# Row maxima flipped by VectorE in 32-column blocks, sent by two queues, and the first attention part in another order

## The chip, the cores and the metric

The kernel runs on the 8 cores of one Trainium2 chip. Each core gets 2 of the 16 sequences and works alone. The metric is the device time in microseconds of the slowest core.

## What is computed

The input is x of shape (16, 512, 128). Three residual blocks follow one another, each on a layer norm of x:

```
x = x + 0.5 * ffn(layernorm(x))      # ternary W1 (512x128) and W2 (128x512), exact gelu
x = x + attention(layernorm(x))      # 16 heads of 8 columns, softmax(q k^T / 4) v, then wo, bo
x = x + 0.5 * ffn(layernorm(x))
```

The biases and the projection weights are drawn large, so that the scores need their row maximum subtracted ahead of the exponential, and products are split into a high and a low part.

## The kernel before, in words

It is written for the five engines by hand: each engine has its own list of instructions, and semaphores order them. TensorE is called PE below, VectorE DVE, ScalarE ACT, GpSimd POOL, SyncE SP. The two sequences of a core are A and B, each 512 positions in T = 4 blocks of 128. A **group** is four heads of one sequence (8 groups, NG = 4 per sequence). A group has two **pairs** of heads (16 pairs, numbered v). A pair has four **units** of 128 positions (64 units, numbered u, with v = u // 4). The group in which a pair lies is g, the half hh.

Each unit is worked on twice.

- `score(k)` on PE (L924) makes the scores of 128 queries against 512 keys for the two heads of the pair, in one of two PSUM double banks `s_pair`. DVE takes their row maxima (`reduce_scores`, L670). A bank is free for the next score once DVE has read it.
- Nine steps later (LEAD = 9) `shifted(u)` on PE (L955) makes the same scores turned, keys down and queries across, with the maximum subtracted by the matmul itself: the maxima stand in extra rows of `q_rows` (rows MAX_ROWS, four of them). ACT takes the exponential from one of three `st_bank` PSUM banks into `probs` (L499). `weighted` on PE (L974) multiplies with the values.

So the maxima of a pair have to come from columns (one number for each query, queries down the partitions) to rows of `q_rows`. Before the change this takes five engines. POOL splits the eight columns of maxima into a high and a low part (`split_max`, L375 and L377, after the fourth reduce of the pair). PE transposes 128x16 numbers into a slot of the `st_bank` ring (`turn_max`, L944, at step 4v + 6). ACT copies the 16 rows out (`max_out`, L507). SP sends them to `q_rows` in one transfer (`load_max`, L264). `shifted` of unit 4v, at step 4v + 9, waits for that transfer. The last pair is transposed apart, at L1091, and copied by DVE at L764.

After each group PE turns the weighted values (`turn_o`, L985) and DVE scales them (`scale`, L677 and L679), in one of the `s_pair` banks.

Queries and keys of groups 1 to 7 come to `q_rows` and `k_rows` by transfers of single rows (`load_rows`, L250). The first eight are sent ahead of the maxima, the rest five behind the transfer of each pair's maxima (LOADS = 5). Those of group 0 are made in place by DVE (`rows_out`, L616).

The first part, up to the ninth score, runs between the first feed-forward block and the steady loop. PE's projections of A and B are put between the first nine scores by the function `between`. ACT evicts the projections (`high_rows` L441, `parts_high` L446, `whole_out` L455 and L453) and centres B (`centred_by_scale`, L428). POOL clears rows and makes low parts (`clear_rows` L325, `low_of_whole` L339, `add_to_v` L333) between its splits.

Of the kernel before, what the change touches and what calls it, by code (L numbers as in the profile page):

```python
# [5 lines left out]
F32 = mybir.dt.float32  # L6
F32R = mybir.dt.float32r
# [5 lines left out]
P = 128  # L13
# [7 lines left out]
TURN = 6  # L21
PROB_SLOTS = 3
LEAD = 9
CENTRED = 4
# [5 lines left out]
LOADS = 5  # L30


def build(nc, x, w1, w2, consts, out):
# [16 lines left out]
    M_IN = 16  # L50
    OF_GROUP = 2 * PAIRS * DH

    with ExitStack() as ctx:
# [64 lines left out]
        m_stage = sb("m_stage", [P, 2, 2 * PARTS * T], F32R)  # L118
        m_turned = sb("m_turned", [2 * PARTS * T, 2, P])
# [53 lines left out]
        rows_in, m_in = sems("rows_in", GROUPS), sems("m_in", GROUPS * PAIRS)  # L173
        rows_clear = sems("rows_clear", NB)
        s_ps, s_used = sem("s_ps"), sem("s_used")
        last_max_turned, last_max_out = sem("last_max_turned"), sem("last_max_out")
        m_high, m_low = sem("m_high"), sem("m_low")
# [16 lines left out]
        ring, place = [], {}  # L194
        for k in range(UNITS + LEAD):
            v, ago = divmod(k - TURN, UNITS_OF_PAIR)
            largest = [("max", v)] if ago == 0 and 0 <= v < LAST_PAIR else []
            scores = [("scores", k - LEAD, s) for s in range(2)] if k >= LEAD else []
            ring += largest + scores if turned_at(k) is None else scores + largest
        for n, what in enumerate(ring):  # L200
            place[what] = n
# [12 lines left out]
        drain = place["scores", UNITS - LEAD, 0]  # L214
# [12 lines left out]
        HALF = slice(0, L // 2), slice(L // 2, L)  # L227

# [3 lines left out]
        def _(e):  # L232
# [61 lines left out]
        def _(e):  # L294
# [62 lines left out]
            inverse_std(A, att)  # L357
            clear_rows(A, q_rows, slice(1, NG))
            for g in range(NG, GROUPS - 1):
                clear_rows(B, k_rows, slice(g, g + 1))  # L360
            inverse_std(B, att)
            low_of_whole(A, 0, q_parts, att[A].q_lo)
            clear_v(A, 1)
            ones_of_v(A)
# [4 lines left out]
            def split_max(v):  # L369

                e.wait_ge(s_used, score_place["unit", UNITS_OF_PAIR * (v + 1) - 1] + 1)
                if v >= 2:
                    e.wait_ge(bank_filled, place["max", v - 2] + 1)
# [833 lines left out]
```

## Time and profile before

| | |
|---|---|
| median of three runs | 144.25 us (144.05 to 144.65) |
| the profiled execution | 144.28 us |
| its span on the slowest core | 142.5 us (the other cores 141.6 to 142.2) |
| what lies around the span | 1.8 us |
| busy share | PE 95%, DVE 76%, ACT 75%, POOL 35% |

The span runs from the first to the last instruction of a core. Busy times overlap between engines, and matmuls overlap each other by some hundredths of a microsecond, so that the step from one start to the next is the better measure of what an instruction takes from its engine.

### The profile page before, as it was taken

To read this page: it belongs to the slowest core of one execution; us is meant where nothing else is said; L and a number is where in the kernel's file an instruction comes from. 1 tells how busy PE (TensorE), PEld (TensorE's weight loads), DVE (VectorE), ACT (ScalarE), POOL (GpSimd) and SP (SyncE) were. 2 spreads that over 40 slices of the span, in tenths; PEclk is the share of its full clock that TensorE was granted. 3 is DMA by queue.
4 is the path that set the end of the run, shared out by engine and by line. 5 is a ranking of instruction groups with operands and counts; after the bars stand their busy time and mean duration, and the time that the engine had idled before them with its cause. 6 is when DMAs were issued, how large, how long until landed. Compare 5 with 4: busy or idle time off the path is not lost.

```text
span 142.5 us, 3032 instructions; the slowest of 8 cores (141.6 to 142.5 us)
## 1 busy us (share of the span) xinstructions
PE 135.4 (95%) x1060; PEld 75.8 (53%) x1060; DVE 108.6 (76%) x187; ACT 107.4 (75%) x221; POOL 50.2 (35%) x85
## 2 busy tenths in 40 slices
PE   4969999998999999999999999999999999999992
PEld 4958997565544334434334344344344335359891
DVE  0874446996999999999999899899899525558711
ACT  4079347699798888888988889789789599765460
POOL 7839689876676622412110100101101100602500
PEclk9999999999999999999999999999999999999999
DMA  3940000103133323231132230000000000000012
GB/s 119 229 152 0 5 0 9 44 18 94 37 82 77 92 45 70 72 87 37 45 93 55 64 77 18 2 7 0 2 2 5 2 2 2 2 5 0 0 74 74
DMA packets 4551, 6.41 MB, mean 45 GB/s; under 512 B 1112, under 2 KB 1976, under 8 KB 4536
## 3 DMA queue, kind: packets, MB, share of 16 engines
q1 hardware_dynamic: 4536, 6.22, 16.9%
q8 instruction: 8, 0.13, 0.4%
q14 instruction: 7, 0.06, 0.1%
HBM read 1.78 MB, written 0.52 MB: 16 GB/s over the span
## 4 chain that ended last, share of the span: by engine, by line
PE 86%; ACT 4%; DMA 4%; DVE 2%; issue 1%; SPq 1%; DVEq 0%
PE shared L974 25%; PE st_bank L955 19%; PE s_pair L924 11%; PE st_bank L828 5%; DMA h<-in_w 4%; PE st_bank L834 3%; PE s_pair L985 3%; PE st_bank L1046 3%; PE shared L828 3%; PE st_bank L944 2%; PE s_pair L800 2%; PE s_pair L806 1%; ACT xn L428 1%; PE shared L844 1%; PE s_pair L955 1%; PE s_pair L1038 1%
## 5 line engine op out<-in xcount | busy, mean ns | idle before, releaser
L670 DVE TENSOR_REDUCE row_max<-s_pair 128x2 f32<-128x1024 f32 x64 | 77.0, 1224 | 6.2 <-PE s_pair L924 4.7
L499 ACT ACTIVATE probs<-st_bank 128x512 f32<-128x512 f32 x122 | 66.1, 602 | 11.2 <-PE st_bank L955 8.4
L955 PE MATMUL st_bank<-q_rows,k_rows 64*128 64x512 f32 x122 | 44.7, 451 | 0.3 <-ACT probs L499 0.3
L924 PE MATMUL s_pair<-k_rows,q_rows 64*128 64x512 f32 x128 | 43.3, 452 | 0.2 <-DVE k_rows L616 0.2
L974 PE MATMUL shared<-probs,v_aug 128*32 128x256 f32 (+1 forms) x456 | 38.8, 417 | 0.0
L955 PEld LDWEIGHTS st_bank<-q_rows,k_rows 64*128 64x128 f32 x122 | 18.8, 184 | 22.3 <-ACT probs L499 15.8
L375 POOL CAST m_stage<-row_max 128x8 fp32r<-128x8 f32 x16 | 3.1, 191 | 57.7 <-DVE row_max L670 57.7
L974 PEld LDWEIGHTS shared<-probs,v_aug 128*32 128x32 f32 x456 | 9.2, 108 | 18.7 <-ACT probs L499 12.2
L924 PEld LDWEIGHTS s_pair<-k_rows,q_rows 64*128 64x128 f32 x128 | 17.0, 184 | 3.1 <-issue 1.3
L422 ACT ACTIVATE h<-s_pair,const 128x512 f32<-128x512 f32 x12 | 7.6, 690 | 5.1 <-PE s_pair L806 2.8
L314 POOL TENSOR_TENSOR rstd<-var_eps,minus_half 128x4 f32<-128x4 f32 x5 | 5.1, 1026 | 11.2 <-DVE var_eps L583 11.1
L852 PE MATMUL shared<-ones 128*128 128x128 f32 x32 | 6.2, 373 | 2.0 <-POOL ident L310 2.0
L828 PE MATMUL st_bank<-w_t,h 128*128 128x128 f32 x64 | 7.8, 275 | 0.0
L828 PEld LDWEIGHTS st_bank<-w_t,h 128*128 128x128 f32 x64 | 7.5, 192 | 0.1
L573 DVE BATCH_NORM_STATS2 stats<-res 128x6 f32<-128x128 f32 x20 | 4.3, 279 | 4.0 <-DMA res<-in_x 4.0
L852 PEld LDWEIGHTS shared<-ones 128*128 128x128 f32 x32 | 5.8, 283 | 2.0 <-POOL ident L310 2.0
L834 PE MATMUL st_bank<-x_t,const 128*128 128x256 f32 (+2 forms) x24 | 6.6, 397 | 0.3 <-ACT x_t L436 0.3
L325 POOL MEMSET q_rows<- 128x1024 f32 (+2 forms) x4 | 6.4, 1592 | 0.0
L325 POOL MEMSET k_rows<- 128x1024 f32 (+1 forms) x5 | 6.3, 1296 | 0.0
L465 ACT ACTIVATE h<-h 128x512 f32<-128x512 f32 x2 | 1.3, 630 | 5.3 <-DMA h<-in_w 5.3
L834 PEld LDWEIGHTS st_bank<-x_t,const 128*128 128x128 f32 x24 | 4.2, 189 | 1.9 <-issue 0.7
L593 DVE SCALAR_TENSOR_TENSOR xn<-res,mean_var,rstd 128x128 f32<-128x128 f32 x12 | 3.4, 345 | 2.3 <-POOL rstd L314 2.3
(144 smaller groups left out, 171.5 us busy)
## 6 DMA issues: line engine op xcount, KB each, us to landing
q_rows<-q_parts SPq DMA_DIRECT2D x28, 64.0 KB, 2.0
k_rows<-k_parts SPq DMA_DIRECT2D x28, 64.0 KB, 2.0
const<-in_consts SPq DMA_DIRECT2D x1, 640.0 KB, 7.0
res<-in_x SPq DMA_DIRECT2D x2, 256.0 KB, 3.3
h<-in_w SPq DMA_DIRECT2D x2, 256.0 KB, 5.9
q_rows<-m_turned SPq DMA_DIRECT2D x16, 8.0 KB
out<-res SPq DMA_DIRECT2D x1, 256.0 KB, 2.0
out<-res SPq DMA_DIRECT2D x2, 128.0 KB, 1.7
```

The costliest lines, as they stand in the source:

```text
L314: e.tensor_tensor(rstd[:, b, :], var_eps[:, b, :], minus_half[:, :], ALU.pow).then_inc(norm[b].step, 1)
L325: i = e.memset(rows[:, groups, :, :].bitcast(F32), 0.0)
L422: e.activation(h[:, b, f, :], h_bank(f), ACT.Gelu, bias=b1_c[:, f:f + 1]).then_inc(ffn[b].h_ready, 1)
L499: e.activation(probs[:, v % PROB_SLOTS, kt, s, :], ring_bank(n)[:, :], ACT.Exp, scale=SCALE)\
L573: i = e.bn_stats(stats[:, b, j, :], res[:, b, j, :])
L670: e.tensor_reduce(row_max[:, v % 2, :, t], score_bank(n)[:, :, :], AX.X, ALU.max).then_inc(s_used, 1)
L828: i = e.matmul(places[j], h[:, b, f, j * P:(j + 1) * P], w2_t[:, f, :], start=(f == 0 and j in starts), stop=(f == FT - 1), skip_group_che ...
L834: return e.matmul(bank[:, cols], weight, x_t[:, b, cols], start=True, stop=True)
L852: e.matmul(shared[:, 0:P], ones[:, :], ones[:, :], start=True, stop=True)
L924: i = e.matmul(score_bank(n)[:, s, :], q_rows[rows, g, hh, t * P:(t + 1) * P], k_rows[rows, g, hh, :], start=True, stop=True)
L955: e.matmul(ring_bank(n)[:, :], k_rows[rows, g, hh, kt * P:(kt + 1) * P], q_rows[rows, g, hh, :], start=True, stop=True).then_inc(bank_fill ...
L974: i = e.matmul(shared[VW * n:VW * n + VW, cols], v_aug[:, b, kt, GROUP * c + n, :], probs[:, slot, kt, s, cols], start=(kt == 0 and half = ...
```

## The change

PE no longer transposes the maxima, and ACT no longer copies them. `split_max` now writes into a tile with 32 columns (BLOCK), and DVE transposes each 32x32 block of it by one instruction (`flip_max`), placed behind the reduce of the next pair's first unit (FLIP = 4; for the first pair one reduce later). The result holds a quarter of the queries in each block of 32 partitions, so four transfers bring it to `q_rows`, each of pieces of 128 bytes: two are issued by SP (`load_max`), two by POOL (`send_max`). `shifted` waits for both queues. The ring of `st_bank` slots has no more places for maxima. SP sends four rows instead of five behind each pair's maxima.

The code from the second feed-forward product of B to step 13 is written out in a new order on PE, DVE, ACT and POOL, and the order of the drain after the last score changes in a few places.

```diff
-TURN = 6
+FLIP = 4
+FILL = 14
-LOADS = 5
+LOADS = 4
...
-        m_stage = sb("m_stage", [P, 2, 2 * PARTS * T], F32R)
-        m_turned = sb("m_turned", [2 * PARTS * T, 2, P])
+        m_stage = sb("m_stage", [P, 2, BLOCK], F32R)
+        m_turned = sb("m_turned", [P, 2, BLOCK])
...
+        def wait_max(e, v):
+            e.wait_ge(m_in[v % 2], M_IN // 2 * (v // 2 + 1))
+            e.wait_ge(m_by_pool[v], M_IN // 2)
+        def max_transfer(e, v, n, landed):
+            g, hh = divmod(v, PAIRS)
+            to = q_rows[MAX_ROWS, g, hh, :].bitcast(F32).rearrange("r (j n i) -> r j n i", j=T, i=BLOCK)
+            e.dma_start(to[:, :, n, :], m_turned[n * BLOCK:n * BLOCK + 2 * PARTS * T, v % 2, :]).then_inc(landed, 16)
...
             def load_max(v):
-                g, hh = divmod(v, PAIRS)
-                if v < LAST_PAIR:
-                    e.wait_ge(bank_used, place["max", v] + 1)
-                else:
-                    e.wait_ge(last_max_out, 1)
-                e.dma_start(q_rows[MAX_ROWS, g, hh, :].bitcast(F32).rearrange("r (j l) -> r j l", l=P),
-                            m_turned[:, v % 2, :]).then_inc(m_in[v], 16)
+                e.wait_ge(m_flipped, v + 1)
+                for n in range(2):
+                    max_transfer(e, v, n, m_in[v % 2])
...
+            def send_max(v):
+                e.wait_ge(m_flipped, v + 1)
+                for n in range(2, P // BLOCK):
+                    max_transfer(e, v, n, m_by_pool[v])
+            clear_v(A, 1)
+            clear_rows(B, k_rows, slice(NG, NG + 1))
+            inverse_std(A, att)
+            ones_of_v(A)
+            clear_rows(A, q_rows, slice(1, NG))
...
+            clear_rows(B, k_rows, slice(GROUPS - 1, GROUPS))
+            send_max(2)
+            low_of_whole(B, 1, k_parts, att[B].k_lo)
+            clear_rows(B, q_rows, slice(NG + 2, GROUPS))
+            for v in range(3, GROUPS * PAIRS):
                 split_max(v)
-                if v == 0:
-                    clear_rows(B, k_rows, slice(GROUPS - 1, GROUPS))
-                    clear_rows(B, q_rows, slice(NG, NG + 1))
-                    low_of_whole(B, 0, q_parts, att[B].q_lo)
...
+                send_max(v)
...
+            def flip_max(v):
+                e.wait_ge(m_low, v + 1)
+                if v >= 2:
+                    wait_max(e, v - 2)
+                e.transpose(m_turned[:, v % 2, :], m_stage[:, v % 2, :].bitcast(F32)).then_inc(m_flipped, 1)
...
+            reduce_scores(3)
+            reduce_scores(4)
+            reduce_scores(5)
+            flip_max(0)
...
+            for n, (kind, index) in enumerate(taken[FILL:], FILL):
                 if kind == "unit":
                     reduce_scores(index)
+                    v, after = divmod(index - FLIP, UNITS_OF_PAIR)
+                    if after == 0:
+                        flip_max(v)
...
-            def turn_max(v):
-                n = place["max", v]
-                ring_free(n)
-                e.wait_ge(m_low, v + 1)
-                e.transpose(ring_bank(n)[0:2 * PARTS * T, 0:P], m_stage[:, v % 2, :].bitcast(F32), ident[:, :])\
-                    .then_inc(bank_filled, 1)
...
                 if kt == 0 and s == 0:
-                    e.wait_ge(m_in[v], M_IN)
+                    wait_max(e, v)
...
+            e.wait_ge(first[B].done, T)
+            project(A, wk_s, shared, att[A].k_ps)
+            score(0)
+            e.wait_ge(q_first[0], 2)
+            project(A, wq_rows[1], st_bank[0], q_rows_ps)
+            score(1)
+            score(2)
+            e.wait_ge(q_first[0], 1)
+            project(A, wk_rows[1], st_bank[2], k_rows_ps)
+            e.wait_ge(whole_done[A], 1)
+            project_v(A, st_bank[1])
+            score(3)
+            score(4)
...
```

**ACT, from the eviction of A's queries on.** L446 and its successor L458 write the high parts, L441 and L453 the rows of group 0, L428 and L440 centre B. Before:

```order
L446 ACTIVATE q_parts<-st_bank,const 128x512
L455 ACTIVATE h<-st_bank,const 128x512
L441 ACTIVATE rows_high<-st_bank,const 128x512 x2
L483 ACTIVATE h<-st_bank,const 128x512
L446 ACTIVATE k_parts<-shared,const 128x512
L455 ACTIVATE h<-shared,const 128x512
L428 ACTIVATE xn<-res,centre,rstd 128x128 x4
L453 ACTIVATE h<-st_bank 128x512
L436 ACTIVATE x_t<-shared 128x512
```

And of the change, the same place:

```order
L458 ACTIVATE q_parts<-st_bank,const 128x512
L467 ACTIVATE h<-st_bank,const 128x512
L458 ACTIVATE k_parts<-shared,const 128x512
L467 ACTIVATE h<-shared,const 128x512
L453 ACTIVATE rows_high<-st_bank,const 128x512
L517 ACTIVATE h<-st_bank,const 128x512
L453 ACTIVATE rows_high<-st_bank,const 128x512
L440 ACTIVATE xn<-res,centre,rstd 128x128 x4
L448 ACTIVATE x_t<-shared 128x512
L465 ACTIVATE h<-st_bank 128x512
```

A's keys are evicted ahead of the second half of group 0's rows, and B's turned input ahead of A's values.

**POOL, from the third split to the fourth.** CAST and TENSOR_TENSOR on `m_stage` are one split. Before, from the second split on:

```order
L375 CAST m_stage<-row_max 128x2x4
L377 TENSOR_TENSOR m_stage<-row_max,m_stage 128x2x4
L333 TENSOR_TENSOR v_aug<-h,const 128x64x8
L339 TENSOR_TENSOR k_parts<-h,k_parts 128x512
L325 MEMSET q_rows 128x1024
L375 CAST m_stage<-row_max 128x2x4
L377 TENSOR_TENSOR m_stage<-row_max,m_stage 128x2x4
L325 MEMSET q_rows 128x2048
L375 CAST m_stage<-row_max 128x2x4
L377 TENSOR_TENSOR m_stage<-row_max,m_stage 128x2x4
```

And of the change, from the second pair's transfers on:

```order
L234 DMA q_rows<-m_turned 4x4x32 x2
L328 MEMSET k_rows 128x1024
L336 TENSOR_TENSOR v_aug<-h,const 128x64x8
L366 CAST m_stage<-row_max 128x2x4
L368 TENSOR_TENSOR m_stage<-row_max,m_stage 128x2x4
L328 MEMSET k_rows 128x1024
L234 DMA q_rows<-m_turned 4x4x32 x2
L342 TENSOR_TENSOR k_parts<-h,k_parts 128x512
L328 MEMSET q_rows 128x2048
L366 CAST m_stage<-row_max 128x2x4
L368 TENSOR_TENSOR m_stage<-row_max,m_stage 128x2x4
L234 DMA q_rows<-m_turned 4x4x32 x2
```

Two transfers stand behind each split, B's low keys have moved from ahead of the third split to behind it, and a clearing of `k_rows` has come in.

**DVE and PE, in the loop.** PE before, about one transposing of maxima:

```order
L955 MATMUL st_bank<-q_rows,k_rows 128x512
L974 MATMUL shared<-probs,v_aug 32x256 x4
L944 MATMUL st_bank<-ident,m_stage 16x128
L955 MATMUL st_bank<-q_rows,k_rows 128x512
L924 MATMUL s_pair<-k_rows,q_rows 128x512 x2
L955 MATMUL st_bank<-q_rows,k_rows 128x512
```

DVE of the change, one group:

```order
L675 TENSOR_REDUCE row_max<-s_pair 128x2 x2
L689 RECIPROCAL inv_sum<-s_pair 128x16
L691 TENSOR_TENSOR attn<-s_pair,inv_sum 128x4x32
L675 TENSOR_REDUCE row_max<-s_pair 128x2 x2
L682 STREAM_TRANSPOSE m_turned<-m_stage 128x32
L675 TENSOR_REDUCE row_max<-s_pair 128x2 x4
L682 STREAM_TRANSPOSE m_turned<-m_stage 128x32
```

L944 of before is gone from PE's list (a loop step there now runs product, shifted, score, shifted), and DVE has two transposes more in each group of eight reduces.

## Rows read from the trace of the kernel before

**Rows 1.** The page: span, busy time by engine, and the chain's shares.
```profile
span 142.5 us, 3032 instructions; the slowest of 8 cores (141.6 to 142.5 us)
...
PE 135.4 (95%) x1060; PEld 75.8 (53%) x1060; DVE 108.6 (76%) x187; ACT 107.4 (75%) x221; POOL 50.2 (35%) x85
...
PE 86%; ACT 4%; DMA 4%; DVE 2%; issue 1%; SPq 1%; DVEq 0%
```

**Rows 2.** One group of the loop: busy time and instructions by engine, clock, DMA.
```profile
76.92:87.85 10.93, 10.93 (x103) 4.45 (x104) 10.13 (x11) 9.41 (x22) 0.79 (x4) 1.00 0.21 52
```

**Rows 3.** PE's timeline in the loop: start, busy us, instruction, shape, count.
```profile
81.71 0.28 PE L944 MATMUL st_bank<-ident,m_stage 128*16 128x128 f32 x1
81.92 0.49 PE L955 MATMUL st_bank<-q_rows,k_rows 64*128 64x512 f32 x1
...
85.68 0.50 PE L955 MATMUL st_bank<-q_rows,k_rows 64*128 64x512 f32 x1
```

**Rows 4.** Instructions on the tile m_stage: duration ns min/median/max, first and last start.
```profile
L375 POOL CAST m_stage<-row_max x16: 190/191/192, 32.3 to 112.8; 128x8 fp32r<-128x8 f32 x16
...
L944 PE MATMUL st_bank<-ident,m_stage x15: 273/277/277, 34.6 to 109.4; 128*16 128x128 f32 x15
...
L1091 PE MATMUL s_pair<-ident,m_stage x1: 278/278/278, 114.6 to 114.6; 128*16 128x128 f32 x1
```

**Rows 5.** DVE's timeline, fill and loop.
```profile
41.57 2.35 DVE L670 TENSOR_REDUCE row_max<-s_pair 128x2 f32<-128x1024 f32 x2
...
47.34 2.39 DVE L670 TENSOR_REDUCE row_max<-s_pair 128x2 f32<-128x1024 f32 x2
...
77.89 0.25 DVE L677 RECIPROCAL inv_sum<-s_pair 128x16 f32<-128x16 f32 x1
...
78.74 1.23 DVE L670 TENSOR_REDUCE row_max<-s_pair 128x2 f32<-128x1024 f32 x1 [0.28 <-PE s_pair L924]
...
80.09 2.39 DVE L670 TENSOR_REDUCE row_max<-s_pair 128x2 f32<-128x1024 f32 x2
```

**Rows 6.** PE's timeline in the first part.
```profile
23.22 1.67 PE L834 MATMUL st_bank<-x_t,const 128*128 128x384 f32 x6
25.13 0.50 PE L924 MATMUL s_pair<-k_rows,q_rows 64*128 64x512 f32 x2 [0.23 <-DVE k_rows L616]
25.56 1.13 PE L834 MATMUL st_bank<-x_t,const 128*128 128x256 f32 x4
...
33.63 1.13 PE L834 MATMUL st_bank<-x_t,const 128*128 128x256 f32 x4 [0.32 <-ACT x_t L436]
...
38.42 0.49 PE L955 MATMUL st_bank<-q_rows,k_rows 64*128 64x512 f32 x1
```

**Rows 7.** ACT's timeline in the first part.
```profile
28.22 0.78 ACT L441 ACTIVATE rows_high<-st_bank,const 128x512 fp32r<-128x512 f32 x1 [0.71 <-PE st_bank L834]
...
30.86 1.64 ACT L428 ACTIVATE xn<-res,centre,rstd 128x128 f32<-128x128 f32 x4
...
32.98 0.60 ACT L436 ACTIVATE x_t<-shared 128x512 f32<-128x512 f32 x1
```

**Rows 8.** POOL's timeline in the first part.
```profile
25.64 1.01 POOL L314 TENSOR_TENSOR rstd<-var_eps,minus_half 128x4 f32<-128x4 f32 x1 [0.90 <-DVE var_eps L583]
...
32.68 0.95 POOL L325 MEMSET k_rows<- 128x1024 f32 x1
...
38.55 1.28 POOL L333 TENSOR_TENSOR v_aug<-h,const 128x512 f32<-128x512 f32 x1
...
43.27 1.81 POOL L325 MEMSET q_rows<- 128x2048 f32 x1
```

**Rows 9.** SP's issue of a pair's maxima, and the page's time to landing.
```profile
36.41 0.56 SPq L264 DMA_DIRECT2D q_rows<-m_turned  x1
...
q_rows<-q_parts SPq DMA_DIRECT2D x28, 64.0 KB, 2.0
```

**Rows 10.** The chain of work that ended last, at step 19.
```profile
50.49 0.42 PE st_bank L955
```

More of the change, by code:

```diff
@@ L192, in turned_at, with place @@
             return g if g >= 0 and rest == 0 else None
[L194 to L201, printed above, removed]
+        ring = [(u, s) for u in range(UNITS) for s in range(2)]
+        def place(u, s):
+            return 2 * u + s
         taken, score_place = [], {}
@@ L430, in centred_by_scale, with x_turned @@
                     i.then_inc(norm[b].step, 1)
-            def x_turned(b, bank, pieces=1):
-                for n in range(pieces):
+            def x_turned(b, bank, pieces=1, which=None):
+                for n in range(pieces) if which is None else which:
                     cols = slice(n * L // pieces, (n + 1) * L // pieces)
@@ L789, in _, with turn @@
         def _(e):
-            def turn(b, norm, places):
-                for j in range(T):
+            def turn(b, norm, places, which=range(T)):
+                for j in which:
                     e.wait_ge(norm[b].step, CENTRED + j + 1)
@@ L1055, in project_out, with shifted_and_score @@
                 i.then_inc(att[b].op_ps, 1)
-            for k in range(UNITS):
-                u = k - LEAD
-                v, ago = divmod(k - TURN, UNITS_OF_PAIR)
-                turned, turns_max = turned_at(k), ago == 0 and v >= 0
-                if turns_max and turned is None:
-                    turn_max(v)
-                if u >= 0:
-                    shifted(u, 0)
-                    score(k, (1, 0))
-                    shifted(u, 1)
-                else:
-                    score(k)
-                between(k)
+            def shifted_and_score(u, k):
+                shifted(u, 0)
+                score(k, (1, 0))
+                shifted(u, 1)
@@ new lines, in _ @@
+            hidden_in_turn(B, first, first[A].h_ready)
+            ffn_out(B, first, in_one(shared), (0,), range(0, 1))
+            ffn_out(B, first, in_one(shared), (0,), range(1, 2))
+            ffn_out(B, first, in_one(shared), (0,), range(2, 3))
+            turn(A, att, in_halves(st_bank[0], st_bank[1]), range(0, 2))
+            turn(A, att, in_halves(st_bank[0], st_bank[1]), range(2, 4))
+            ffn_out(B, first, in_one(shared), (0,), range(3, 4))
+            e.wait_ge(const_in, 16)
@@ new lines, in _ @@
+            score(5)
+            e.wait_ge(att[B].xt, 2)
+            e.wait_ge(k_first, 3)
+            project(B, wq_s, st_bank[2], att[B].q_ps)
+            score(6)
+            score(7)
+            e.wait_ge(whole_done[A], 3)
+            project(B, wk_s, st_bank[1], att[B].k_ps)
+            project_v(B, shared, range(T // 2))
+            score(8)
+            project_v(B, shared, range(T // 2, T))
+            shifted_and_score(0, 9)
+            shifted_and_score(1, 10)
+            shifted_and_score(2, 11)
@@ L1070, in _ @@
+            shifted_and_score(3, 12)
+            shifted_and_score(4, 13)
+            for k in range(FILL, UNITS):
+                u = k - LEAD
+                turned = turned_at(k)
+                shifted_and_score(u, k)
                 if turned is not None:
-                    if turns_max:
-                        turn_max(v)
                     turn_o_between(turned)
```

244 lines of the change are left out of this document (112 added, 132 removed).

## The prediction

> **What bounds the kernel now.** I read the page first. PE is busy for 135.4 of the span's 142.5 us, and the chain that ended last runs through PE for 86% [rows 1]. An average over the whole span says nothing of a stage, so the stretches of the loop come next: in one group PE is busy for all of 10.93 us, DVE for 10.13, ACT for 9.41, at a granted clock of 1.00 [rows 2]. PE has no idle time there. So what is taken off PE in the loop shortens it, until DVE needs as long.
>
> How near is DVE? Reduces back to back follow each other at 2.35 - 1.22 = 1.13 us, though one lasts 1.23 [rows 5]. The row of busy time counts reduces that PE's pace holds apart. After the reciprocal at 77.89 the next reduce starts at 78.74: 0.85 us, in which the scaling is done and PE refills the bank [rows 5]. So DVE could do a group in 8 x 1.13 + 0.85 = 9.9 us, a microsecond under PE.
>
> POOL is busy for 35% of the span only [rows 1], but its work lies in the first 50 us, and there it is nearly full. That is the stage to look at, since the change gives POOL transfers.
>
> **The loop's term.** A transposing of maxima is 0.28 us long, and the next matmul starts 0.21 after it (81.71 to 81.92) [rows 3]. There are 15, and one apart at the end [rows 4]. The three of pairs 0 to 2 fall ahead of the first product with the values, where DVE's reduces set the pace, and count in the term below. The other twelve give back 12 x 0.205 = **2.46 us**. The one at the end gives 0.21: PE is busy on both sides of it, and the drain's new order moves work on a PE that has no idle time to lose, so I cost it at nothing (PE's own work covers it; without that cover the layer norm of A behind it would be late by some tenths).
>
> On DVE two transposes of 32 columns come in for each group. No row shows one. From below it is nothing; from above it is the 0.25 us of the reciprocal [rows 5]. I take 0.15, as it is a small instruction. Then DVE needs 9.9 + 0.3 = 10.2 us against PE's 10.93 - 0.41 = 10.52. PE stays the bound at either end of the price, up to 0.3 us for a flip. The flip stands one reduce behind the pair's last, and POOL's split takes two instructions of 0.2 us [rows 4], under the 1.13 of that reduce: no wait on DVE, as long as POOL is free. ACT loses its copy for each pair, which PE does not wait for.
>
> **The way of the maxima.** In the loop the flip of a pair can run when the reduce of 80.09 is over, at 81.25 (one step of 1.16) [rows 5]; the shifted scores that need it start at 85.68 [rows 3], 85.47 without the transposing between. That leaves 4.1 us after a flip of 0.15, and 4.4 for the other pair of a group, where PE's turn of the values comes between. SP issues a transfer in 0.56 and a row transfer has landed 2.0 after its issue [rows 9]: two issues and a landing are about 2.6. POOL's issue is not in the trace. It lies between SP's 0.56 [rows 9] and 1.28, the longest single operation that POOL does on a 128x512 tile [rows 8]. I take 1.0: a transfer of 16 short pieces is a small job on POOL, and its small job with a long fixed time, the power on 4 columns, takes 1.01 [rows 8]. So POOL's second transfer lands 1.0 + 2.0 + 0.1 = 3.1 after the flip. No wait in the loop.
>
> The Trainium skill, DMA: Bandwidth & Descriptors, Specifications, puts the first byte of a transfer from GpSimd at about 1 us and of one from SP at about 0.6. SP's 0.56 here agrees with the second; no row of this trace shows the first, and by it, taken as the issue, the sum would be the 142.4 below.
>
> **The first part.** PE's product list there is the same work in another order, so I followed the chain by the steps of the rows. A score takes 0.43 from start to next start (25.13 to 25.56), a projection 1.06 (its 1.13 less the 0.07 that overlaps) [rows 6]. A's queries end at 23.22 + 1.67 = 24.89. Now A's keys come next (to 25.95), then the first score (26.38; 0.8 later than before), second half of the queries (27.44), scores 1 and 2 (28.30), second half of the keys (29.36). ACT evicts those 0.17 later and 0.68 long, and centres B from 30.21, where it stood at 30.86 [rows 7]. Before, ACT had waited 0.71 for PE at 28.22 and evicted A's keys after that [rows 7]. B's turned input then starts at about 32.38 instead of 32.98 [rows 7], as PE's turn of B hangs on the centring. PE's projection of B's queries, which waited 0.32 for it at 33.63 [rows 6], starts at 33.03. From there to the first shifted score PE has 4.79 us of work (to 38.42) [rows 6], now without a transposing but with a wait of about 0.2 for a reduce. It starts at 37.82: **0.6 us earlier**.
>
> Its maxima must be there. The fourth reduce stands behind DVE's rows for the second keys, which start when ACT is done at 30.2 and which I take as long as ACT's 0.78 for the same tile [rows 7]; it ends at about 32.25. Two reduces on, the first flip runs at 34.5. POOL has split and cleared two blocks (0.95 each [rows 8]) by 34.7 and issues two transfers. The second goes out at 35.7 and lands at 37.7, just in time; with 1.28 it is 0.2 late. From 37.8 to the first product DVE's reduces set the pace as before, so the 0.6 is carried on.
>
> **POOL's lateness.** Up to the fourth split POOL now has a list without a gap. The first transfers end at 36.7, the second split waits for its reduce to 37.05. Then follow splits (3 x 0.41), low parts and the value add (3 x 1.28), two clearings of 0.95 and one of 1.81 [rows 8], together 8.6 with the hundredths by which neighbours overlap, and four issues. At 1.0 the fourth split is done at 37.05 + 8.6 + 4.0 = 49.65. The flip of pair 3 is due behind reduce 16, which started at 47.34 [rows 5] and would let the flip in at 48.5 - 0.6 = 47.9. DVE stands for 1.75 us, and behind the flip in its queue are the reduces that PE's scores wait for. Reduce 17 ends at 49.65 + 0.15 + 1.23 = 51.03. Score 19 needs it; its step was at 50.49 [rows 10], and would be at 49.69 without the 0.6 and a transposing. **PE loses 1.35 us, once**: later POOL has only splits, transfers and a few adds. The load of 64 rows is not late: group 2's last rows leave SP by 42.4 and are wanted near 46; later groups have over 2 us.
>
> At 0.56 POOL is done at 47.9 and nothing is lost. At 1.28 its first transfers end at 37.3, and it is done at 51.0: PE loses 2.7. Each 0.1 on the issue is 0.4 on POOL.
>
> **The sum.** The profiled execution took 144.28, 0.03 over the median, so nothing is corrected. 144.28 - 2.46 - 0.21 - 0.60 + 1.35 = 142.36, so **142.4 us**; with POOL's issue at its bounds 141.0 and 143.7.
>
> **Rivals.**
> 1. POOL's issue is short (0.7 or less), DVE never waits for a split: 141.0. For it: most of a transfer's way is no work of the issuing engine, as SP's 0.56 shows [rows 9]. Against: SP does nothing but issue.
> 2. POOL's issue is long (1.2 or more): 143.5 to 144.3, nearly no change. For it: POOL is slow on everything with arithmetic [rows 8].
> 3. Slower: the maxima come late in every pair. PE stands at the shifted scores when POOL's second transfer lands more than 4.1 us (odd pairs) or 4.4 (even) after the flip. To pass 145.0 the 13 pairs of the loop must lose 2.6 us, 0.2 each, so it decides from about 4.5 us on; at 5.0 they lose 13 x 0.75 = 9.7 less what the late split already cost, and the time is near 151. For it: pieces of 128 bytes from two queues, and the flip writes just before POOL reads. Against: 3.1 by the rows. In the Trainium skill, SBUF — State Buffer, Who interferes with whom, descriptors made by GpSimd are held up while VectorE runs in a two-port mode, and reductions never do that. Here POOL's cast beside the reduces took 190 to 192 ns in all 16 cases [rows 4], so the reduces at least do not hold POOL, and the trace agrees so far.
> 4. The flip is dear: over 0.3 us DVE sets the loop. At 0.5 a group takes 9.9 + 1.0 = 10.9, as now, the loop's term is gone, and POOL's lateness hides in it: 144.28 - 0.21 - 0.6 + 0.4 = 143.9.
>
> **Chances.** The forecast 0.45 (141.5 to 143.2), short issue 0.25, long issue 0.15, late maxima 0.08, dear flip 0.07. The range for 8 in 10 takes in the two bounds of the issue and the dear flip, less the outermost parts: 140.7 to 144.2. This kernel can be told from no change at about 0.5%, 143.5 to 145.0. Faster: the forecast, the short issue and a third of the long one, 0.75. Same: the rest of the long one, and the dear flip, 0.17. Slower: the late maxima, 0.08.
>
> **What would show it.** In the changed profile the loop's groups take 10.5 us with PE busy throughout; a reduce to reduce step of 1.13 is still seen on DVE somewhere. The first shifted score starts at 37.8. DVE idles once, for 1 to 2 us near 48 to 50, ahead of the flip of pair 3 and on account of POOL's split, and PE stands about 1.3 us behind it. POOL's row has two issues of about 1.0 for each pair. The prediction is wrong if the groups stay near 10.9, if PE waits for transfers of maxima pair after pair, or if the stall near 49 is missing or twice as long.

## The result

The change is faster. Its median is 143.28 us (141.56 to 143.91, six runs) against 144.22 us (144.05 to 144.65) of the kernel before on the same chip; the ratio is 0.986, with a 95% interval from 0.982 to 0.991. The profiled execution took 141.56 us with a span of 139.8, that is 2.72 less than the profiled 144.28 of before. Ratios here and below leave out executions more than 1.5% above the fastest of the same kernel, here the change's three slowest of six, in which single cores ran at a lower clock; the ratio of the medians alone is 0.993.

Two numbers need one explanation each: why the profiled execution gained 2.72 us, and why most other executions gained only 0.3 to 1.7 (against the median of before). First the page of the profiled execution, the rows that answer to [rows 1].

```profile
span 139.8 us, 3031 instructions; the slowest of 8 cores (138.8 to 139.8 us)
...
PE 131.2 (94%) x1044; PEld 73.2 (52%) x1044; DVE 108.5 (78%) x202; ACT 105.1 (75%) x206; POOL 68.6 (49%) x117
...
PE 47%; DVE 33%; issue 8%; POOL 8%; DMA 3%; DVEq 0%; POOLq 0%
```

PE lost 16 instructions and 4.2 us of busy time. What moved most is the chain: PE's share fell from 86% to 47%, DVE's rose from 2% to 33%. PE and DVE now wait for each other.

The loop by groups, from one `turn_o` to the next (same columns as [rows 2]):

```profile
53.44:64.08 10.64, 10.50 (x100) 4.05 (x100) 10.10 (x13) 9.10 (x20) 5.67 (x11) 1.00 0.26 59
64.08:74.75 10.67, 10.53 (x100) 4.07 (x100) 10.15 (x13) 9.14 (x20) 4.36 (x10) 1.00 0.21 52
74.75:85.81 11.06, 10.60 (x100) 4.13 (x101) 10.29 (x13) 9.14 (x19) 3.35 (x9) 1.00 0.21 51
85.81:96.51 10.70, 10.55 (x100) 4.10 (x101) 10.18 (x13) 9.16 (x20) 2.78 (x8) 1.00 0.22 53
96.51:107.17 10.66, 10.52 (x100) 4.07 (x100) 10.14 (x13) 9.14 (x20) 3.06 (x9) 1.00 0.02 2
```

PE's work in a group is 10.50 to 10.55 us, but the group lasts 10.64 to 10.70: some 0.14 us in which PE stands ahead of `turn_o`. One group took 11.06. PE's timeline at the places that matter:

```profile
25.47 0.50 PE L921 MATMUL s_pair<-k_rows,q_rows 64*128 64x512 f32 x2
...
32.43 1.13 PE L873 MATMUL st_bank<-x_t,const 128*128 128x256 f32 x4
...
37.01 0.49 PE L944 MATMUL st_bank<-q_rows,k_rows 64*128 64x512 f32 x1
...
41.49 0.47 PE L944 MATMUL st_bank<-q_rows,k_rows 64*128 64x512 f32 x1 [0.58 <-DMA q_rows<-m_turned]
...
43.22 0.64 PE L963 MATMUL shared<-probs,v_aug 128*32 128x256 f32 x8
...
53.44 0.66 PE L974 MATMUL s_pair<-ident,o_sb 128*128 128x128 f32 x4 [0.20 <-DVE row_max L675]
...
83.74 0.47 PE L944 MATMUL st_bank<-q_rows,k_rows 64*128 64x512 f32 x1 [0.35 <-issue]
```

Against [rows 6] the first shifted score starts 1.41 us earlier (37.01 against 38.42). The first product with the values starts at 43.22, where it stood at 44.70: 1.48 of the 2.72 are won by then. The eight steps to the first `turn_o` give 0.06 (10.22 against 10.28), the five groups 0.93 (53.73 from 53.44 to 107.17, against 54.66 from 54.98 to 109.64), the rest 0.25. At 41.49 and 83.74 stand the first shifted scores of a pair. At 41.49 PE waited 0.58 us for maxima. Only this one of the eight cores waited so long there, and it cost nothing: the first `turn_o` came 27.97 us behind the first score, and 27.94 to 28.06 on the other seven. What the wait of 0.35 at 83.74 ended on is not named; it lies in the group of 11.06.

The transfers and the flips, all instructions on the tile `m_turned`:

```profile
L234 SPq DMA_DIRECT2D q_rows<-m_turned x32: 520/547/557, 34.1 to 111.7; - x32
L234 POOL DMA_DIRECT2D q_rows<-m_turned x32: 567/581/812, 34.4 to 112.0; - x32
L682 DVE STREAM_TRANSPOSE m_turned<-m_stage x16: 200/202/211, 33.9 to 110.9; 128x32 f32<-128x32 f32 x16
...
  POOL m_stage L368: 0.9, 2
...
DMA to landing us min/median/max: 1.6/1.7/3.4
```

An issue holds POOL for 0.58 us, nearly as long as SP (0.55). DVE stood 0.9 us in all, in two waits, for a split.

Now the other executions. The profile of the change taken again (first experiment below) caught one. Busy time and clock of core 5, then of core 7, over the same four stretches:

```profile
38.00:41.00 3.00, 3.00 (x15) 1.44 (x12) 3.00 (x5) 3.00 (x7) 2.99 (x5) 1.00 0.23 56
41.00:44.00 3.00, 2.67 (x19) 1.22 (x17) 3.00 (x4) 2.95 (x7) 2.92 (x5) 1.00 0.34 86
44.00:47.00 3.00, 2.99 (x34) 1.09 (x28) 3.00 (x4) 2.46 (x5) 2.98 (x4) 1.00 0.26 64
47.00:50.00 3.00, 3.00 (x28) 1.19 (x27) 2.56 (x4) 2.48 (x6) 2.38 (x6) 1.00 0.15 36
```
```profile
38.00:41.00 3.00, 2.94 (x12) 1.43 (x12) 3.00 (x4) 3.00 (x8) 3.00 (x5) 0.99 0.25 61
41.00:44.00 3.00, 3.00 (x15) 1.13 (x13) 3.00 (x4) 2.27 (x5) 2.90 (x6) 0.50 0.22 54
44.00:47.00 3.00, 3.00 (x20) 1.20 (x16) 1.44 (x2) 1.08 (x2) 2.76 (x4) 0.50 0.35 88
47.00:50.00 3.00, 3.00 (x28) 0.96 (x24) 2.44 (x3) 2.29 (x5) 0.89 (x3) 0.87 0.00 0
```

The clock is the third number from the end: 1.00 is the level of 2.4 GHz, 0.50 that of 1.2. On core 7 it fell at 41 us and came back in the last stretch; PE got 20 matmuls done from 44 to 47 instead of 34. Ahead of the fall PE ran the steps between the first shifted score and the first product with the values, in which DVE's reduces set the pace. Core 5 ran the same steps and did not fall. Core 6 of the same execution fell too, right behind a wait for maxima:

```profile
41.76 0.76 PE L944 MATMUL st_bank<-q_rows,k_rows 64*128 64x512 f32 x1 [0.67 <-DMA q_rows<-m_turned]
```

The metric is the slowest of eight cores, and in ten of the change's eleven executions (six here, five in the next section) some core fell.

### The profile page after: what moved, and what is told of

Its sections match the earlier page's. It is cut to its first block, busy times and chain, and to the rows that moved or that the text cites. A ratio compares the mean times of both kernels' runs of the same rounds, so it can differ in the third digit from the quotient of the medians.

```text
span 139.8 us, 3031 instructions; the slowest of 8 cores (138.8 to 139.8 us)
## 1 busy us (share of the span) xinstructions
PE 131.2 (94%) x1044; PEld 73.2 (52%) x1044; DVE 108.5 (78%) x202; ACT 105.1 (75%) x206; POOL 68.6 (49%) x117
## 4 chain that ended last, share of the span: by engine, by line
PE 47%; DVE 33%; issue 8%; POOL 8%; DMA 3%; DVEq 0%; POOLq 0%
DVE row_max L675 27%; PE shared L963 11%; PE st_bank L944 6%; PE st_bank L867 5%; PE s_pair L974 3%; PE s_pair L921 3%; DMA res<-in_x 3%; PE st_bank L1035 3%; PE shared L867 3%; PE st_bank L873 2%; PE s_pair L839 2%; POOL q_rows L234 1%; DVE m_turned L682 1%; PE s_pair L845 1%; POOL k_rows L328 1%
## 5 line engine op out<-in xcount | busy, mean ns | idle before, releaser
L675 DVE TENSOR_REDUCE row_max<-s_pair 128x2 f32<-128x1024 f32 x64 | 76.2, 1216 | 3.5 <-PE s_pair L921 2.7
L944 PE MATMUL st_bank<-q_rows,k_rows 64*128 64x512 f32 x122 | 44.3, 445 | 0.9 <-DMA q_rows<-m_turned 0.6
L944 PEld LDWEIGHTS st_bank<-q_rows,k_rows 64*128 64x128 f32 x122 | 18.3, 184 | 25.5 <-ACT probs L490 19.0
L234 POOL DMA_DIRECT2D q_rows<-m_turned x32 | 18.6, 582 | 14.2 <-DVE m_turned L682 14.0
L891 PE MATMUL shared<-ones 128*128 128x128 f32 x32 | 5.7, 350 | 2.0 <-POOL ident L313 2.0
L891 PEld LDWEIGHTS shared<-ones 128*128 128x128 f32 x32 | 5.3, 260 | 2.0 <-POOL ident L313 2.0
L974 PE MATMUL s_pair<-ident,o_sb 128*128 128x128 f32 x28 | 4.6, 285 | 0.9 <-DVE row_max L675 0.2
```

Of the source, the lines that this page charges most:

```text
L234: e.dma_start(to[:, :, n, :], m_turned[n * BLOCK:n * BLOCK + 2 * PARTS * T, v % 2, :]).then_inc(landed, 16)
L675: e.tensor_reduce(row_max[:, v % 2, :, t], score_bank(n)[:, :, :], AX.X, ALU.max).then_inc(s_used, 1)
L891: e.matmul(shared[:, 0:P], ones[:, :], ones[:, :], start=True, stop=True)
L944: e.matmul(ring_bank(n)[:, :], k_rows[rows, g, hh, kt * P:(kt + 1) * P], q_rows[rows, g, hh, :], start=True, stop=True).then_inc(bank_fill ...
L974: i = e.transpose(bank[:, j * P:(j + 1) * P], o_sb[:, j * P:(j + 1) * P], ident[:, :])
```

## Experiments

**The change again.** No edit.

> The changed kernel once more, with nothing altered, as the control of this set and as a second sample of its times, which lay between 141.6 and 143.9 us. Theory 1: the scatter belongs to the program (cores of it show a granted clock of 0.976 to 0.988 and are 1 to 2.5 us longer than the rest), so the times scatter again by 2 us and some core shows a clock under 1. Theory 2: the scatter was that chip's, and the times lie within 0.5 us here, near 141.6. The loop's groups take 10.65 us by both.

Measured: 143.15 us (142.19 to 144.11), ratio 0.991 (0.987 to 0.996). In every one of its five runs at least one core showed a mean clock of 0.976 or 0.988, another set of cores each time; cores at 1.00 had spans of 138.6 to 140.4. The scatter belongs to the program. Not all of it is the clock: core 3 of the profile kept 1.00, but PE stood 1.21 us at the first shifted score of pair 2 (on what is not named), and its first `turn_o` came 28.96 us behind the first score instead of 27.95.

**A fuller fill.** In the five steps between the first shifted score and the first product, PE runs the second shifted score twice into the same bank.

```diff
-                e.matmul(ring_bank(n)[:, :], ...).then_inc(bank_filled, 1)
+                for _ in range(times):
+                    i = e.matmul(ring_bank(n)[:, :], ...)
+                i.then_inc(bank_filled, 1)
...
-            shifted_and_score(0, 9)
+            shifted_and_score(0, 9, (1, 2))
...
```

> In the five steps between the first shifted score and the first weighted sum TensorE runs the second shifted score of each step twice into the same bank (five matmuls more, about 0.21 us each, in steps of 1.13 us of which TensorE fills 0.85). Theory A, single cores fall to a clock of 0.5 near 41 us because TensorE is kept waiting by VectorE in these steps: with the fuller steps every core shows 1.00, the scatter goes, and the median comes out at 141.3 to 142.0 us, 1.2 to 1.8 below the change. Rival B, the thin stretch that matters lies earlier (29 to 33 us, waits of 0.42 and 0.13): one to three cores still fall, and the median stays at 143.2 within 0.4. Rival C, the added matmuls lengthen the steps: 0.2 to 1.0 us more on undisturbed cores.

Measured: 141.53 us, ratio 0.981 (0.980 to 0.982); five of six runs within 141.28 to 141.76, one at 143.57 with a core at 0.988. In the profile every core has a clock of 1.000; the first and the last of the eight:

```profile
core 0: 139.6 us, clock 1.000
...
core 7: 139.5 us, clock 1.000
```

Theory A holds: five matmuls more, whose results are thrown away, make the kernel 1.6 us faster at the median (141.53 against 143.15), because hardly a core falls any more. Nothing else became shorter: cores that kept their clock have spans of 139.2 to 139.6 here and lay between 138.6 and 140.4 in the change. Three kernels further down were built on this one and left its maxima in time. Of their executions and this kernel's, 24 in all, two had a fallen core (0.988 in both), against ten of eleven of the change. In the four profiles 13 cores still waited 0.28 to 0.62 us at the first shifted score of pair 1 and none of them fell, so the filler did not work by taking that wait away. The kernel is ahead of both, the change and the one before.

**The same fill in the kernel before.** The same doubled matmuls, for units 0 to 4.

> The kernel before with the same five doubled shifted scores. Its clock shows 1.00 on all cores already, so by theory A (the doubled matmuls give only the clock) they give it nothing: 144.0 to 144.6 us. Rival, they shorten something else, or before too lost clock: 143.5 us or less.

Measured: 144.58 us, ratio 1.002 (1.000 to 1.005). It had hardly a clock to win back (in 11 of its 12 executions no core fell), and won nothing.

**Flips in the old order.** The flips and their four transfers in the kernel before, its order of the first part and of the drain kept.

```diff
-                if turns_max and turned is None:
-                    turn_max(v)
...
+                    v, after = divmod(index - FLIP, UNITS_OF_PAIR)
+                    if after == 0 and v >= 0:
+                        flip_max(v)
...
             for v in range(GROUPS * PAIRS):
                 split_max(v)
...
+                send_max(v)
```

> The flips with their four transfers are put into the kernel before; the order of the first part and of the drain stays that of before. Theory A, the gain has two sources: the groups come down to 10.65 to 10.70 us as in the changed kernel, since turn_o still waits for VectorE, while the first shifted score stays about 13.0 to 13.3 us behind the first score (11.5 in the changed kernel): 142.6 to 143.1 us. Rival B, the first part is earlier because TensorE and ScalarE lose the transposings and their evictions there: first shifted score 12.0 us or less behind the first score, and 141.6 to 142.0 us. On the clock: if the new order of the first part is what lets single cores fall to a granted clock of 0.5, no core falls here and all spans agree within 1 us; if the flips alone do it, one to three cores show 0.976 to 0.988 again.

Measured: 147.22 us, ratio 1.020 (1.018 to 1.021): slower than before. Neither theory had that. PE's timeline on core 7, and its busy time there:

```profile
40.09 0.46 PE L951 MATMUL st_bank<-q_rows,k_rows 64*128 64x512 f32 x1 [1.72 <-issue]
...
45.41 0.76 PE L951 MATMUL st_bank<-q_rows,k_rows 64*128 64x512 f32 x1 [0.95 <-DMA q_rows<-m_turned]
```
```profile
38.00:40.00 2.00, 0.36 (x4) 0.17 (x2) 1.27 (x2) 0.60 (x1) 1.92 (x5) 1.00 0.22 52
40.00:42.00 2.00, 1.91 (x9) 1.28 (x9) 1.17 (x2) 1.41 (x3) 2.00 (x3) 0.71 0.01 2
42.00:44.00 2.00, 2.00 (x9) 1.30 (x8) 2.00 (x3) 1.80 (x5) 1.85 (x3) 0.50 0.31 75
```

The first shifted score of pair 0 stood for its maxima: POOL sends them behind the low part of B's queries, at 37.52. PE stood 1.72 us, the clock fell behind it, and it fell on all eight cores (0.964 to 0.988). Without that wait the first shifted score would lie 13.27 us behind the first score (25.10 to 40.09 less 1.72); before it was 13.29, in the change it is 11.54. So, the wait taken off, the new order gave the whole gain of the first part, and it also keeps the maxima in time, which the flips alone do not. The groups came down by the flips alone: in 38 of 40 (five on each core) they took 10.65 to 10.71 us, as in the change.

**POOL held longer.** After each of the first three sends POOL clears a spare tile twice.

```diff
             for n in range(2, P // BLOCK):
                 max_transfer(e, v, n, m_by_pool[v])
+            if v < 3:
+                for n in range(2):
+                    e.wait_ge(spared, 2 * v + n)
+                    e.memset(spare[:, :], 0.0).then_inc(spared, 1)
```

> After each of the first three sends POOL clears a spare tile twice (about 0.4 us each), which holds POOL as long as two issues of 1.0 us instead of 0.58 would. Theory A, the step of the sum was right and only its duration was off: the fourth split is done near 49.7 instead of 47.4, the flip of pair 3 waits some 2 us, and undisturbed cores end 1.3 to 2.0 us later than those of the changed kernel (spans 140.7 to 141.5 instead of 139.3 to 140.0). Rival, VectorE and TensorE take a late split up in slack that the sum did not count: spans within 0.4 of the changed kernel's.

Measured: 143.09 us, ratio 0.992 (0.991 to 0.994); three cores fell in the profile, and the others' spans are 139.9 to 140.8. A clearing took only 0.33 us, so the lateness was smaller than planned. DVE on core 0:

```profile
42.43 0.21 DVE L688 STREAM_TRANSPOSE m_turned<-m_stage 128x32 f32<-128x32 f32 x1 [0.24 <-POOL m_stage L370]
...
48.53 0.21 DVE L688 STREAM_TRANSPOSE m_turned<-m_stage 128x32 f32<-128x32 f32 x1 [1.39 <-POOL m_stage L370]
```

DVE stood 1.39 us ahead of the flip of pair 3, 1.04 more than the change's 0.35, and 0.24 ahead of another. The first `turn_o` came 29.25 us behind the first score (25.28 to 54.53) instead of 27.97: 1.28 later for 1.28 of waits on DVE. Theory A's mechanism holds. A late split goes on to PE in full. That the median is nevertheless the change's lies in the clock: the one execution in which no core was below 0.999 took 143.06, where the change's profiled one took 141.56. The three cores that fell are the three on which PE had waited 0.56 to 1.07 us for pair 1's maxima.

**POOL's order.** `send_max(1)` ahead of the low part of B's queries, and split and send of pair 3 ahead of the last clearing.

```diff
-            low_of_whole(B, 0, q_parts, att[B].q_lo)
             send_max(1)
+            low_of_whole(B, 0, q_parts, att[B].q_lo)
...
-            clear_rows(B, q_rows, slice(NG + 2, GROUPS))
...
                 if v == 3:
+                    clear_rows(B, q_rows, slice(NG + 2, GROUPS))
```

> In GpSimd's list the transfers of pair 1 go ahead of B's low queries, and the fourth split goes ahead of the clearing of two blocks. Theory 1: the two waits of the changed kernel (0.58 us of TensorE for the maxima of pair 1 at 41.5 us, 0.35 us of VectorE for the split of pair 3 at 47.1 us) go, and as nothing else is late there, the time falls by 0.3 to 0.6 us. Theory 2: VectorE paces TensorE in that stretch and has slack behind it, so the waits cover other waits and the time stays within 0.1 us.

Measured: 144.53 us, ratio 1.002 (0.999 to 1.005), a miss. POOL and PE of core 5, which kept its clock:

```profile
37.48 1.15 POOL L234 DMA_DIRECT2D q_rows<-m_turned  x2 [1.25 <-DVE m_turned L682]
38.64 1.29 POOL L342 TENSOR_TENSOR q_parts<-h,q_parts 128x512 fp32r<-128x512 f32 x1
```
```profile
47.56 0.46 PE L944 MATMUL st_bank<-q_rows,k_rows 64*128 64x512 f32 x1 [1.17 <-issue]
```

POOL stood 1.25 us for the flip, and the low part, which in the change is made in that time, stood behind it. All that followed on POOL was late by that, the maxima of pair 2 among it, and PE stood 1.17 us at that pair's first shifted score. So it went on cores 4 and 5. On the other six PE stood as long, 1.12 to 1.18 us, at the first `turn_o`, waiting for DVE: on core 0 the flip of pair 2 had stood 0.81 us for its split and that of pair 4 0.92, as the moved clearing now stood ahead of pair 4's split on POOL (at 53.14). So both halves of the edit cost time.

**All transfers on SP.** On top of the fuller fill.

```diff
-                for n in range(2):
+                for n in range(P // BLOCK):
                     max_transfer(e, v, n, m_in[v % 2])
...
-            send_max(v)
```

> On top of the fuller fill: all four row transfers of a pair are issued by SP, none by POOL (2.3 us of SP in a row instead of 1.15 beside 1.15 on POOL; POOL is spared 18.6 us). Theory A, the split over two queues is worth what it saves behind the flip: the last transfer leaves 0.7 to 1.1 us later, the first shifted score of a pair waits for it in the fill and at times in the loop, and the time is 0.4 to 1.5 us above the fuller fill's. Rival B, POOL's issues are the dear part and landing has slack: the same within 0.3 us, or up to 0.4 us less.

Measured: 145.06 us, ratio 1.004 (1.001 to 1.007): 3.5 us above the fuller fill, so theory A's direction and more than twice its size. SP and PE of core 0, and PE's clock:

```profile
56.90 2.84 SPq L255 DMA_DIRECT2D q_rows<-q_parts  x2
59.83 1.19 SPq L255 DMA_DIRECT2D k_rows<-k_parts  x2
61.07 2.27 SPq L232 DMA_DIRECT2D q_rows<-m_turned  x4
```
```profile
64.44 0.49 PE L934 MATMUL st_bank<-q_rows,k_rows 64*128 64x512 f32 x1 [1.73 <-DMA q_rows<-m_turned]
```
```profile
66.00:68.00 2.00, 2.00 (x12) 1.02 (x16) 1.45 (x2) 1.69 (x5) 0.00 (x0) 0.50 0.25 60
```

The flip was done at 58.66, but SP was busy with rows until 61.02. PE stood 1.73 us for the maxima, and behind that the clock fell on six of eight cores (0.987 to 0.988). All eight stood 1.62 to 1.74 there. Cores 2 and 6, which did not fall, have spans of 141.9 and 141.4, where the fuller fill's are 139.2 to 139.6: some 2 of the 3.5 us are waits, and the falls came on top.

**What `turn_o` waits for.** Five kernels look at the 0.14 us in which PE stands in a group. In the first, `turn_o` comes behind the step's product.

```diff
                 shifted_and_score(u, k)
-                if turned is not None:
-                    turn_o_between(turned)
...
+                if turned is not None:
+                    turn_o_between(turned)
```

> In the loop TensorE turns the values of a group after its product with the values in that step, not ahead of it. Theory 1: in the changed kernel the turn waits 0.2 us for VectorE's reduce to free the bank, a wait that the transposing of maxima had covered in every second pair; with the product (0.57 us) in its place the groups take 10.45 us instead of 10.66, 1.2 us less in all. Theory 2: VectorE with its two flips sets the group, and TensorE only waits elsewhere: the groups stay at 10.65 us.

Measured: 144.61 us, ratio 1.000 (0.997 to 1.004), groups of 10.86 to 11.05 on core 0, and two cores falling in the profile. PE of core 0:

```profile
53.65 0.64 PE L963 MATMUL shared<-probs,v_aug 128*32 128x256 f32 x8 [0.36 <-ACT o_sb L499]
54.22 0.66 PE L974 MATMUL s_pair<-ident,o_sb 128*128 128x128 f32 x4
```

`turn_o` no longer waits, but now the product waits longer: it needs the bank that ACT is still copying out. A miss.

Next, filler work of one matmul in that step, in one kernel ahead of the step's score, by (2, 1), and in another behind it, by (1, 2). The second stands on top of the fuller fill.

```diff
-                shifted_and_score(u, k)
+                shifted_and_score(u, k, (1, 1) if turned is None else (2, 1))
```

> In each step that ends with turn_o TensorE runs its first shifted score twice (one matmul more per group, about 0.21 us), ahead of turn_o. Theory A, turn_o waits there for VectorE to free its bank: the matmul fits into that wait, groups stay at 10.64 to 10.70 us. Rival B, TensorE's own work sets the group and the waits are its own: groups of 10.85 to 10.90, five of them 1.0 us more on undisturbed cores.

> On top of the fuller fill: in each step that ends with turn_o the second shifted score runs twice, so that the added 0.21 us stand behind the step's score and directly ahead of turn_o. Theory A, turn_o waits some 0.2 us for VectorE, and what stands ahead of it is free as long as it doesn't delay a score: groups stay at 10.64 to 10.70 us, the time within 0.3 of the fuller fill's 141.53. Rival B, TensorE's work alone sets the group: 10.85 to 10.90, and 1.0 to 1.4 us more.

Measured: ahead of the score 144.54 us and groups of 10.85 to 10.91 on core 0 (ratio 1.001, 0.999 to 1.003, with cores falling as in the change); behind it 141.44 us and groups of 10.66 to 10.68 on core 0 (0.979, 0.975 to 0.983). The first would speak for PE's work as the bound, and taken alone it misled: the later score delays DVE's reduce, so the wait moves with it. The second shows that 0.21 us of matmul directly ahead of `turn_o` cost nothing.

Then the score of the following step ahead of both shifted scores, and last a shifted score of that step ahead of `turn_o` (both on the fuller fill).

```diff
-                shifted_and_score(u, k)
+                if turned_at(k - 1) is None:
+                    shifted_and_score(u, k)
+                else:
+                    score(k, (1, 0))
+                    shifted(u, 0)
+                    shifted(u, 1)
```

In the second of the two, `shifted(u, 0)` is left out there and this stands ahead of `turn_o`:

```diff
                 if turned is not None:
+                    shifted(u + 1, 0)
                     turn_o_between(turned)
```

> On top of the fuller fill: in the step that follows turn_o the score runs ahead of both shifted scores instead of between them. Theory A, VectorE is the partner that sets the group: it waits 0.31 us for this score behind the scaling, falls behind by that, and frees turn_o's bank 0.2 us late a group later; with the score 0.33 us earlier both waits go, and groups come down to 10.43 to 10.50 us, the time to 140.2 to 140.9. Rival B, the waits are slack and TensorE's own work sets the group: 10.64 to 10.70, and 141.3 to 141.8. Rival C, the score then waits for its bank and TensorE idles: groups of 10.75 or more.

> On top of the fuller fill: the first shifted score of the step behind turn_o runs ahead of turn_o, in the 0.2 us in which turn_o waits for VectorE, and the next step keeps its score and one shifted score. Theory A, turn_o's wait is a latency (score, reduction of 1.14 us, bank free) that is free for work which the next step then has not to do: groups come down by 0.05 to 0.2 to 10.45 to 10.60 us, the time to 140.3 to 141.3. Rival B, a shifted score that runs alone costs as much as the pair of which it was half: groups stay at 10.65 to 10.75, the time at 141.4 to 142.0.

Measured: 141.56 us, ratio 0.980 (0.975 to 0.984), groups of 10.67 to 10.69 on core 0; and 141.86 us, 0.982 (0.980 to 0.984), groups of 10.69 to 10.72. In the first DVE waits 0.30 one step later instead; the pace of DVE behind the scaling is not what holds `turn_o`. It is a latency: the score of the step before has to be there, and its reduce of 1.2 us to be over, before the bank is free. In the second the wait is used, but the moved score was half of a pair that ran on PE side by side, and alone it cost as much as the wait:

```profile
74.18 0.65 PE L945 MATMUL st_bank<-q_rows,k_rows 64*128 64x512 f32 x2
74.77 0.66 PE L976 MATMUL s_pair<-ident,o_sb 128*128 128x128 f32 x4
...
75.92 0.51 PE L921 MATMUL s_pair<-k_rows,q_rows 64*128 64x512 f32 x2
76.26 0.39 PE L945 MATMUL st_bank<-q_rows,k_rows 64*128 64x512 f32 x1
```

From 74.18 to `turn_o` it is 0.59 with two shifted scores, where one and the wait took 0.53 (74.22 to 74.75 in the change), and the next step is 0.66 as ever.

## Why the prediction came out as it did

The time was forecast at 142.4 with 140.7 to 144.2; the median is 143.28. The direction was right, but the sum got near by luck: for an execution without a fallen core (141.56) it is 0.8 too high, by errors that partly cancel, and the fall of the clock, for which it has no term, added 1.7.

- **POOL's lateness, +1.35, failed.** The step took 1.0 us for POOL's issue, by the power on 4 columns [rows 8]. It is 0.58, so the fourth split was done at 47.41 instead of 49.65, and DVE stood 0.35 us there instead of 1.75. Rival 1 had the right mechanism, and its 141.0 is near the profiled 141.56, but it too is near by cancelling: DVE did wait 0.35, and the two terms below were off there as well. How a late split passes to PE was right (POOL held longer: 1.28 for 1.28). Nor did the 1 us to the first byte, by which the sum would have been the same, come out as POOL's time. The prediction set SP's issue of 0.56 beside a first byte; an issue is not a landing, which for SP's row transfers came after 2.0 [rows 9]. In the Trainium skill, Perfetto Trace Analysis, DMA Instruction — SWDGE (GPSIMD), the profile's end of such an instruction is when its descriptors are written, not when data has moved. The rows agree in so far as 0.58 went by on POOL and 1.7 to landing.
- **The loop's term, -2.46, was too large.** PE's work fell by what was said: 10.93 less 0.41 is 10.52, and its busy time is 10.50 to 10.55. But groups take 10.66, since `turn_o` waits for the bank that DVE reads. Before, one of a group's two transposings stood directly ahead of `turn_o` ([rows 3] show the other), and the filler behind the score shows that 0.21 us there are free. So this one can have cost nearly nothing. DVE was weighed by its busy time for a whole group, 10.2, and by that it had room; the wait is a latency at one place. Five groups gave 0.93 instead of 2.05: 0.70 went to this wait (5 x 0.14), 0.40 to the group of 11.06. The eight steps ahead of them gave 0.06 instead of 0.41: DVE's 0.35 for the split of pair 3 lies there, and the first `turn_o` waited as well (0.20).
- **The first part, -0.60, was too small.** The first shifted score came 0.81 earlier than worked out. 0.48 of it lie ahead of the first score, which was put at 25.95 (26.38 is its end) and came at 25.47: 0.21 were won in loading (PE is as far ahead at 10 us, where no code is altered yet, and the first score's start differs by 1.2 us between the cores of one execution, so this part is not shown to come from the change), 0.16 are the overlap that the sum left out between a busy end and the next start, 0.11 a shorter step of the keys (0.95). From the first score to the centring of B it took 4.10 instead of 4.26, from B's queries to the first shifted score 4.58 instead of 4.79; between those 0.04 was lost. The steps were right, the durations at their seams were not.
- **The transfers, "no wait in the loop", failed in part.** The median landing of 1.7 was shorter than the 2.0 of the sum [rows 9], the longest 3.4. Maxima held PE for 0.58 at 41.49; the 0.35 at 83.74 stands at the same instruction, but its releaser is not named. Late maxima pair after pair, rival 3, did not come in the change; single ones did, and no term stands for them (0.58 at no cost here, 1.0 us on core 3 of the repeat, if it was maxima that it waited for). With the flips in the old order and with all transfers on SP they did, at single pairs, and both kernels ended slower than before.
- **The flip** was taken at 0.15: the next reduce starts 0.12 to 0.13 behind its start (0.19 behind the first). The end's 0.21 for the last transposing is about what the part behind the last group gave (0.25, with all else that changed there).
- **The clock** was in no step, and it is most of the 1.7 us between the profiled execution and the median: with the fuller fill, where hardly a core falls, the median is 141.53. Here the +1.35 for POOL, which did not come, hid it.

What stays open is why one core falls and the next does not with the same instructions. Falls are more frequent behind late maxima, but these do not explain them all. In six profiles with the change's order and no filler (the change, its repeat, POOL held longer, POOL's order, `turn_o` behind the product, filler ahead of the score; 48 cores) nine cores waited 0.55 us or more at pair 1's first shifted score, and six of the nine fell; of the other 39 three fell near 41 us, core 7 of the repeat among them, with no such wait. Which of the removed transposings and the new order tips it is open too. In the kernel before a fall is rare (a single core in two of 71 executions, of 146.32 and 148.10 us); flips in the old order fell behind a wait of 1.72 us, so they do not tell the two apart. The Trainium skill, TensorE: Matmul & The Clock Gate, A second HAM failure mode: psum-queue depth-cycling, tells of a kernel whose short idle times between groups of matmuls made the clock go down and up. Core 7 above, whose PE timeline names no wait from 30.07 (0.42 us for DVE) to its fall at 41, would fit that, and so would the fuller fill; that short idle times were the cause is not shown.

## What to carry to other kernels

When work is taken off the engine that sets the pace, ask at each place what it covered: a transposing ahead of a wait was free, and PE's instructions, needed or not, can also keep its clock up. Look at the granted clock of every core, not of the profiled slowest one alone, and try filler matmuls in a stretch where PE is paced by another engine. A transfer is priced twice, by what its issue takes from the engine's queue and by when it lands; what stands ahead of it in that queue can cost more than both.

## What was not expected of the hardware

- The issue of a transfer of 16 pieces on POOL takes 0.58 us (567 to 812 ns), nearly SP's 0.55, and its pieces land after 1.7 us at the median and 3.4 at the most.
- A DVE transpose of 128x32 f32 is 0.20 us long and the next reduce starts 0.12 to 0.13 behind its start.
- Single cores fell from 2.4 to 1.2 GHz for part of the program, mostly near 41 us, in a program whose PE is 94% busy. Five matmuls whose results are thrown away all but ended this. A fall that cost core 7 all of 41 to 47 us delayed its first `turn_o` to 30.20 us behind its first score (24.95 to 55.15) instead of 27.97.
